# Layer 0's attention: four heads in four column strips, softmax sums by GpSimd and TensorE

## What was changed

A tile index now runs over the four heads first: a row is the four tiles (j = 0 to 3) of one u. Once per row, for the row before, TensorE visits four column strips, one head in each, for both chunks. The column of ones is gone: for most rows GpSimd adds two rows of exponentials tile by tile into `esum`, and TensorE sums these over the partitions with a 128x32 block of ones (`pair_sums`); in the last group and the second half of the one before it TensorE sums the exponentials directly (`direct0`). The sums stand in PSUM on the partitions where they are needed: VectorE inverts them there (128x512), ScalarE copies the output, GpSimd scales it, and the way through device memory goes. The score banks become three of 512 columns, one exponential per chunk; the banks of the maxima become three. `qp` gets a third buffer.

```diff
-        OB0 = (6, 7)
-        st_bank = lambda u: 2 + 2 * (u % 2)
+        OB0, RB0 = 6, 7
+        st_bank = lambda c: 3 + c % 3
...
         def tile0(b, g, j, u):
 
-            return b * NT0 + (g * GT + j * UT + u)
-
-        def head0(b, g, j):
-
-            return b * H0 + (g * R0 + j)
+            return b * NT0 + (g * GT + u * R0 + j)
+
+        def chunk0(b, g, j, u, i):
+
+            return 2 * tile0(b, g, j, u) + i
+
+        def round0(b, g, u, i):
+
+            return b * (KV0 * C0) + g * C0 + 2 * u + i
+
+        def pair0(b, g, p):
+
+            return b * NPAIR + 2 * g + p
+
+        def direct0(g, u):
+
+            return g == KV0 - 1 or (g == KV0 - 2 and u >= 2)
...
         def item_bank(g, k):
 
-            return SB0 + (g * NI0 + k) % 2
+            n = g * NI0 + k
+            return SB0 + n % 2 if n < NE0 else SB0 + (n - NE0) % 3
 
         def ahead0(g, i):
 
-            if i < 10:
-                q, first, second, third = g + 1, [2 * i + 12], [2 * i + 13], []
-            elif i == 10:
-                return [], [], [(g + 2, 0)] if g + 2 < KV0 else []
-            else:
-                q = g + 2
-                first, second, third = [([], [1], [2]), ([3], [4], [5]), ([6], [7], []), ([8], [9], []), ([10], [11], [])][i - 11]
-            return [[(q, k) for k in ks] if q < KV0 else [] for ks in (first, second, third)]
+            places = [2 * i + 12, 2 * i + 13]
+            return [(g + 1 + k // NI0, k % NI0) for k in places if g + 1 + k // NI0 < KV0]
...
                 def scores0(g, j, u):
 
-                    n = tile0(b, g, j, u)
                     if j == 0 and u == 0:
                         pe.wait_ge(m_packed[g % 2], b * (KV0 // 2 * 16) + (g // 2 + 1) * 16)
-                    pe.wait_ge(exp0_done, n + GT + 1)
                     for i in range(2):
-                        c = 2 * u + i
-                        mm = pe.matmul(ps[:, st_bank(u) + i, :], kp[0:NK0 + 2, g % 3, c * P:(c + 1) * P],
-                                       qp[0:NK0 + 2, g % 2, j, :], start=True, stop=True)
-                    mm.then_inc(st_ready, 1)
-
-                def pv0(g, j, u):
-
-                    if u == 0:
-                        pe.wait_ge(o0_free, head0(b, g, j) + (H0 + 1))
-                        if j == 0:
-                            pe.wait_ge(vx_ready, b * KV0 + g + 1)
-                    n = tile0(b, g, j, u)
-                    pe.wait_ge(exp0_done, n + (GT + 3))
-                    parts = 1 if u == 0 else 2
-                    for h in range(parts):
-                        q = slice(h * T // parts, (h + 1) * T // parts)
-                        for i in range(2):
-                            o = ps[i * VR:i * VR + VO, OB0[j % 2], q]
-                            mm = pe.matmul(o, vx[:, g % 2, 2 * u + i, 0:VO], ex[:, (g * GT + j * UT + u) % RX0, i * T:(i + 1) * T][:, q],
-                                           start=u == 0, stop=u == UT - 1, skip_group_check=True)
+                        c, n = 2 * u + i, chunk0(b, g, j, u, i)
+                        pe.wait_ge(exp0_done, n + 1)
+                        pe.matmul(ps[:, st_bank(n - 2 * b * NT0), :], kp[0:NK0 + 2, g % 3, c * P:(c + 1) * P],
+                                  qp[0:NK0 + 2, g % 3, j, :], start=True, stop=True).then_inc(st_ready, 1)
+
+                def strip(j):
+                    return slice(j * HD0, (j + 1) * HD0)
+
+                def pv0(g, u, i):
+
+                    first, last = u == 0 and i == 0, u == UT - 1 and i == 1
+                    if first:
+                        pe.wait_ge(vx_ready, b * KV0 + g + 1)
+                        pe.wait_ge(ones0_laid, 1)
+                        if b * KV0 + g > 0:
+                            pe.wait_ge(o0_free, b * KV0 + g)
+                    if first and direct0(g, u):
+                        pe.wait_ge(inv0_done, b * KV0 + g)
+                    pe.wait_ge(exp0_done, chunk0(b, g, R0 - 1, u, i) + 4)
+                    for j in range(R0):
+                        e = ex[:, (tile0(b, g, j, u) - b * NT0) % RX0, i * T:(i + 1) * T]
+                        mm = pe.matmul(ps[strip(j), OB0, :], vx[:, g % 2, 2 * u + i, :], e, start=first, stop=last, skip_group_check=True)
+                    if direct0(g, u):
+                        for j in range(R0):
+                            e = ex[:, (tile0(b, g, j, u) - b * NT0) % RX0, i * T:(i + 1) * T]
+                            mm = pe.matmul(ps[strip(j), RB0, :], ones0[:, :], e, start=first, stop=last, skip_group_check=True)
                     mm.then_inc(pv0_done, 1)
 
+                def pair_sums(g, p):
+
+                    pe.wait_ge(pair_added, R0 * (pair0(b, g, p) + 1))
+                    if p == 0:
+                        pe.wait_ge(ones0_laid, 1)
+                        if b * KV0 + g > 0:
+                            pe.wait_ge(inv0_done, b * KV0 + g)
+                    for i in range(2):
+                        for j in range(R0):
+                            mm = pe.matmul(ps[strip(j), RB0, :], ones0[:, :], esum[:, j, i * T:(i + 1) * T],
+                                           start=p == 0 and i == 0, stop=p == 1 and i == 1, skip_group_check=True)
+                    mm.then_inc(pair_used, 1)
+
 
                 wait_acc(A_Q0 + 8)
-                pe.wait_ge(vx_ready, b * KV0 + 1)
-                pending = []
                 for g in range(KV0):
                     for i in range(GT):
-                        first, second, third = ahead0(g, i) if g + 1 < KV0 else ([], [], [])
-                        stream0(first)
-                        scores0(g, i // UT, i % UT)
-                        stream0(second)
-                        pending.append((g, i // UT, i % UT))
-                        if i % 2 == 1 and len(pending) > LAG0:
-                            for n in range(2):
-                                pv0(*pending.pop(0))
-                        stream0(third)
-                for step in pending:
-                    pv0(*step)
-
+                        u, j = divmod(i, R0)
+                        scores0(g, j, u)
+                        if g + 1 < KV0:
+                            stream0(ahead0(g, i))
+                        if g == KV0 - 2 and i == 15:
+                            pair_sums(g, 0)
+                        if j == R0 - 1 and (g > 0 or u > 0):
+                            for half in range(2):
+                                pv0(*((g, u - 1) if u > 0 else (g - 1, UT - 1)), half)
+                        if g < KV0 - 2 and i == 15:
+                            pair_sums(g, 0)
+                        if 0 < g < KV0 - 1 and i == 7:
+                            pair_sums(g - 1, 1)
+                for i in range(2):
+                    pv0(KV0 - 1, UT - 1, i)
...
                 def exp0(g, j, u):
 
-                    n = tile0(b, g, j, u)
-                    k = st_bank(u)
-                    s = ps[:, k:k + 2, :].rearrange("p a n -> p (a n)")
-                    sc.wait_ge(st_ready, n + 1)
-                    i = g * GT + j * UT + u
-                    if i >= RX0:
-                        sc.wait_ge(pv0_done, n - RX0 + 1)
-                    sc.activation(ex[:, i % RX0, :], s, ACT.Exp).then_inc(exp0_done, 1)
-
-                def low_out0(g, j):
-
-                    sc.wait_ge(pv0_done, tile0(b, g, j, UT - 1) + 1)
-                    sc.wait_ge(sum0_stored[j % 2], sum0_count(b, g, j) - 32)
-                    sc.copy(low0[0:VR + VO, j % 2, :], ps[0:VR + VO, OB0[j % 2], :]).then_inc(low0_out, 1)
+                    n = tile0(b, g, j, u) - b * NT0
+                    row = g * UT + u - 2
+                    if row >= 0:
+                        sc.wait_ge(pv0_done, round0(b, *divmod(row, UT), 1) + 1)
+                    if row >= 0 and not direct0(*divmod(row, UT)):
+                        sc.wait_ge(pair_added, R0 * pair0(b, row // UT, row % UT // 2) + j + 1)
+                    for i in range(2):
+                        c = chunk0(b, g, j, u, i)
+                        sc.wait_ge(st_ready, c + 1)
+                        sc.activation(ex[:, n % RX0, i * T:(i + 1) * T], ps[:, st_bank(c - 2 * b * NT0), :], ACT.Exp).then_inc(exp0_done, 1)
+
+                def out0(g):
+
+                    sc.wait_ge(pv0_done, round0(b, g, UT - 1, 1) + 1)
+                    sc.copy(act[:, g, :], ps[:, OB0, :]).then_inc(o0_free, 1)
...
                     for i in range(GT):
-                        exp0(g, i // UT, i % UT)
-                        if i % UT == 0 and g * R0 + i // UT >= 2:
-                            low_out0(*divmod(g * R0 + i // UT - 2, R0))
-                low_out0(KV0 - 1, R0 - 2)
+                        exp0(g, i % R0, i // R0)
+                        if i == 4 and g > 0:
+                            out0(g - 1)
                 for t in range(2):
                     sc.wait_ge(act0_done, b * KV0 + t + 1)
                     a_split(t, G_WO0 + t)
-                low_out0(KV0 - 1, R0 - 1)
```

(134 more changed lines are left out.)

## The program it belongs to

```python
x = _rmsnorm(_layernorm(x), ln_w)                  # 512 queries, 1024 context rows, float32
q = x @ wq.T   # 32 heads of 32
k = ctx @ wk.T; v = ctx @ wv.T                     # 8 key/value heads, each used by 4 query heads
scores = einsum('bhqd,bhkd->bhqk', q, k) / sqrt(32)
attn = softmax(scores, axis=-1)
out = einsum('bhqk,bhkd->bhqd', attn, v)
x = x + out.reshape(B, 512, 1024) @ wo.T
```

## Where the time went without the edit

| What | Value |
|---|---|
| median of 3 runs | 3579.4 us (3578.32 to 3580.08) |
| profiled execution, its own time | 3576.93 us |
| its span | 3575.1 us |
| busy, whole span: TensorE / VectorE / ScalarE / GpSimd | 97% / 51% / 44% / 22% |
| 190 to 370 us (five groups, batch 0): TensorE / VectorE / ScalarE / GpSimd busy | 176.22 / 126.36 / 88.77 / 10.07 us |
| granted TensorE clock in that stretch | 1.00 |

### One profiled run, no edit

How to read it: one execution, slowest core, us unless ns; L and a number is a source line. 1 busy time by engine, 2 the same in 40 slices (tenths; PEclk the granted TensorE clock), 3 DMA queues, 4 the chain that set the end, 5 groups by cost and what they waited for, 6 DMA issues and landing times.

```text
span 3575.1 us, 44023 instructions
## 1 busy us (share of the span) xinstructions
PE 3481.3 (97%) x17312; PEld 2719.4 (76%) x17312; DVE 1827.2 (51%) x2492; ACT 1565.1 (44%) x2231; POOL 802.0 (22%) x424
## 2 busy tenths in 40 slices
PE   7999999999999999999989999999999999999998
PEld 6655678788888888887776556787888888888876
DVE  5767333355355455454457763234554554544544
ACT  3344522455455455454323445224554554544542
POOL 4100343201201201201441004432012022022023
PEclk9999999999999999999999999999999999999999
DMA  5211233312212212101252113343121121121012
GB/s 162 64 38 42 96 121 134 115 33 60 68 27 68 60 27 69 59 22 33 79 172 59 40 37 104 116 150 101 27 68 60 27 74 54 27 74 54 21 39 77
DMA packets 223070, 246.52 MB, mean 69 GB/s; under 512 B 48624, under 2 KB 157168, under 8 KB 222832
## 3 DMA queue, kind: packets, MB, share of 16 engines
q1 hardware_dynamic: 222864, 243.71, 22.7%
HBM read 197.77 MB, written 33.29 MB: 65 GB/s over the span
## 4 chain that ended last, share of the span: by engine, by line
PE 88%; DVE 6%; ACT 2%; DMA 2%; POOL 1%; issue 1%; SPq 1%; DVEq 0%; ACTq 0%
PE ps L728 22%; PE ps L730 21%; PE ps L729 21%; PE ps L858 9%; PE ps L886 7%; PE ps L817 5%; PE ps L869 2%; DVE half L1584 2%; ACT e L1271 1%; DMA graw<-in_w_kv_dram 1%; DVE nmax L1728 1%; POOL gl L1347 1%; PE ps L792 1%; DVE act L1504 1%; POOL cl L1347 0%
## 5 line engine op out<-in xcount | busy, mean ns | idle before, releaser
L1124 ACT ACTIVATE ph<-ps 128x512 fp32r<-128x512 f32 x768 | 459.2, 598 | 759.4 <-PE ps L858 759.3
L1483 DVE TENSOR_TENSOR pl<-ps,ph 128x512 fp32r<-128x512 f32 x768 | 511.5, 685 | 324.6 <-ACT ph L1124 323.2
L1728 DVE TENSOR_REDUCE nmax<-ps 128x1 f32<-128x1536 f32 x256 | 449.9, 1758 | 389.1 <-PE ps L730 388.8
L1347 POOL TENSOR_TENSOR gl<-graw,gh 128x1024 fp32r<-128x1024 f32 (+1 forms) x204 | 422.0, 2069 | 763.7 <-ACT gh L1124 763.5
L1124 ACT ACTIVATE gh<-graw 128x1024 fp32r<-128x1024 f32 (+1 forms) x204 | 188.4, 923 | 678.4 <-PE ps L730 654.1
L1347 POOL TENSOR_TENSOR qwl<-qraw,qwh 128x1024 fp32r<-128x1024 f32 x64 | 154.3, 2411 | 1427.7 <-ACT qwh L1124 1427.7
L858 PE MATMUL ps<-ident,e 128*128 128x128 f32 x3072 | 457.9, 272 | 0.9 <-ACT e L1271 0.9
L858 PEld LDWEIGHTS ps<-ident,e 128*128 128x128 f32 x3072 | 380.8, 140 | 101.8 <-issue 1.8
L1271 ACT ACTIVATE e<-ps,nmax 128x1536 f32<-128x1536 f32 x256 | 394.2, 1540 | 115.2 <-DVE nmax L1728 115.2
L1584 DVE TENSOR_REDUCE half<-ps 128x1 f32<-128x512 f32 x512 | 350.8, 690 | 159.1 <-PE ps L817 153.1
L1195 ACT ACTIVATE ex<-ps 128x1024 f32<-128x1024 f32 x256 | 259.6, 1024 | 262.4 <-PE ps L869 262.4
(11 more groups left out here) (176 smaller groups left out, 5573.6 us busy)
## 6 DMA issues: line engine op xcount, KB each, us to landing
graw<-in_wo_dram SPq DMA_DIRECT2D x80, 512.0 KB, 3.5
qraw<-in_wq_dram SPq DMA_DIRECT2D x64, 512.0 KB, 4.9
craw<-in_ctxT_dram SPq DMA_DIRECT2D x32, 512.0 KB, 3.6
rb<-inv1s SPq DMA_DIRECT2D x64, 256.0 KB, 4.0
graw<-in_w_kv_dram SPq DMA_DIRECT2D x48, 256.0 KB, 2.6
graw<-in_wq_dram SPq DMA_DIRECT2D x16, 512.0 KB, 4.6
qp<-qh SPq DMA_DIRECT2D x128, 64.0 KB, 2.0
graw<-in_wbase_dram SPq DMA_DIRECT2D x16, 512.0 KB, 3.5
```

What stands on the lines that cost most here:

```text
L1124: return sc.activation(o, i, ACT.Copy, scale=scale)
L1347: return po.tensor_tensor(o, i, h.bitcast(F32), ALU.subtract)
L1483: return v.tensor_tensor(o, i, h.bitcast(F32), ALU.subtract)
L1728: v.tensor_reduce(nmax[:, j % 2, t:t + 1], ps[:, s_bank(j, t):s_bank(j, t) + 3, :].rearrange("p a n -> p (a n)"), X, ALU.max, negate=True) ...
```

## Measured

Change in run time: +2.3%.

| | Before | After |
|---|---|---|
| median, same chip | 3579.2 us (4 runs) | 3659.9 us (4 runs, 3659.34 to 3664.97) |
| ratio after / before | | 1.0229, 95% interval 1.0211 to 1.0246 |
| span of the profiled execution | 3575.1 us | 3658.2 us |
| layer 0's attention, batch 0: first score matmul to first output-projection matmul | 130.6 to 407.5 = 276.9 us | 130.7 to 447.1 = 316.4 us |

The attention of one batch element became 39.5 us longer. Twice that is 79 us, nearly the whole difference of the spans (83 us). The forecast was 3604 us: the direction came, and the change was three times the size.

The account below looks back on a forecast made before the run. TensorE bounded layer 0's attention before; with one esum buffer every second row goes at GpSimd's pace. Two rows take 19.1 us instead of 18.0, +1.1 x 24 = +26 us, end groups cancelling: 3604 us, range 3555 to 3690.

Parts of the forecast that it names:

- one buffer for the pair sums: Layer 0's attention: adds of a pair wait for TensorE's sums of the pair before, the next row's exponentials for those adds.
- GpSimd's pace: Every second row from group 1 on: one 128x1024 add takes GpSimd 2.4 us, three adds 7.3 us.
- the row that waits: Every second row from group 1 on: adds 7.3, exponential 0.6, last scores and maxima 0.9, values 1.9, together 10.7 us.
- 19.1: Two rows of layer 0's attention after the change: 10.7 us plus 8.4 us for the row after it.
- The 18.0 us: Two rows of layer 0's attention before the change, from which the forecast counts +1.1 us x 24 = +26 us.
- The first and the last group: Per batch, the first group gains some 10 us without the wait; the last loses as much by direct sums and late exponentials.
- the 4.6 us for the scores and maxima of a row: TensorE's share of each four-tile row beside the value and sum stretches: 2 x 4.6 in two rows without waits.
- Four strips overlap: Value matmuls: if four strips overlap as two do, a row needs one 1.9 us stretch, not two; otherwise time passes 3700 us.
- The way to the other side: GpSimd's adds keep ahead of exponentials, rows stay TensorE-bound, time falls to about 3500 us; faster overall was given 0.27.
- hidden in the row that waits: VectorE's 128x512 reciprocal, estimated at 3 to 4 us, hides in the slow row.
- the 14.9 us that the prediction gave for rows without waits: Two rows of layer 0's attention without waits: about 2 x 4.6 + 3 x 1.9 = 14.9 us.

## Review

### Why the prediction was right in direction and wrong in size

**The main cause, as forecast: one buffer for the pair sums.** The prediction said that every second row (four tiles, one per head) would wait for GpSimd's adds. GpSimd's adds of a pair of rows could not begin before TensorE had used the sums of the pair before, and the next row's exponentials waited for them. Between 190 and 370 us GpSimd waited 72.5 us for TensorE, the exponentials 47.8 us for GpSimd's adds, and TensorE was busy for 152.9 us of 180 where it had been busy for 176.2. With a second set of pair sums and nothing else changed, the kernel took 3567.9 us instead of 3659.9: all of the slowdown of 81 us came back, and beside the kernel before on its own chip (3577.4 us) it was 10 us faster. With two sets, and the inverse cut to 64 of its 512 columns, a row of the kind that waits took 6.6 us, against up to 13.2. So neither the four strips nor the speed of GpSimd's adds caused the loss, but the order that the single buffer forces.

**GpSimd's pace was priced right.** The prediction took 2.4 us for an add of 128x1024 from another operation of this size; the adds took 2.36 us. The Trainium skill (GPSIMD Engine Reference, 3.1 Elementwise — side-by-side cycle accounting) gives 4497 ns for a float32 add of 2048 elements per partition; half of it, an estimate of 2.25 us, agrees with the trace to about 5%.

**The step that failed: the row that waits was priced at full clock.** The prediction made it from three adds and an exponential (7.9 us), the last scores and maxima (0.9) and the value matmuls (1.9): 10.7 us, with no term for the clock. It took 12.3 to 13.2. In a row of 255.21 - 242.03 = 13.2 us the adds and the exponential came as priced, 250.06 - 242.03 = 8.0 us; the scores and maxima behind them took 251.63 - 250.06 = 1.6 us instead of 0.9, and the value matmuls 255.21 - 251.63 = 3.6 us instead of 1.9. The granted clock of this last stretch was 0.50, that is 1.2 instead of 2.4 GHz, where TensorE had been busy for 6.29 of the 9.60 us before it; from 190 to 370 us it was 0.82. The Trainium skill (TensorE: Matmul & The Clock Gate, What's actually happening) says that the throttled state is the default and that activity releases it; the trace agrees, with a granted clock of 1.00 from 190 to 370 us before the change and 0.82 after it. One run shows the clock's part in the loss directly: when the changed kernel made some maximum matmuls several times over in that wait, the granted clock was 1.00, such a row took 10.8 us, and the kernel took 3625.9 us, 34 us less for more work.

**The sum closes.** From 189.13 to 316.21 us, six pairs of rows took (316.21 - 189.13) / 6 = 21.2 us each, where the prediction had 19.1. 2.1 us in 24 pairs are 50 us of the 56 by which 3604 fell short of 3659.9. The visits that these figures are read from, in the kernel before (line 886) and in the changed one (line 828):

```profile
159.96 1.92 PE L886 MATMUL ps<-ex,vx 128*33 128x512 f32 x12
...
342.35 1.92 PE L886 MATMUL ps<-ex,vx 128*33 128x512 f32 x12
...
189.13 3.25 PE L828 MATMUL ps<-ex,vx 128*32 128x512 f32 x16
...
316.21 2.86 PE L828 MATMUL ps<-ex,vx 128*32 128x512 f32 x16
```

Three smaller things lie under this sum. The 18.0 us that the prediction took for two rows of the kernel before came from one stretch between two visits; over five whole groups they took (342.35 - 159.96) / 10 = 18.2 us, so the forecast was some 6 us too long there. The first and the last group, which the prediction let cancel, did not quite: the attention of batch 0 became 39.5 us longer, the twelve pairs that wait make 12 x (21.18 - 18.24) = 35 of these, and about 4 us are left for the two groups. And the 4.6 us for the scores and maxima of a row stood without a reason, where the prediction's own reading of the kernel before gave 5.2; that they took 4.7 is luck as far as the prediction shows.

**Four strips overlap, as was supposed.** Sixteen instructions for four heads and two chunks took 1.9 us, what two strips had taken for half of the work, so a row needed one such stretch for its values instead of two. In the kernel with two sets of pair sums the buffers of the four strips have different names, and its trace shows the four starting at 206.53, 206.53, 206.54 and 206.55 us and the next four 0.43 us later. The Trainium skill (TensorEngine Tiling (Array Packing), Key Properties) says that different tiles of the array load and multiply in parallel; these starts agree.

**The way to the other side was real, and was called too cheap.** The prediction said that with adds that keep ahead of the exponentials the time would fall to about 3500 us. With two sets it was 3567.9. The 3.35 us inverse, which the prediction rightly took to be hidden in the row that waits, then comes out of hiding: it stops the maxima for 3.1 us once in a group, the clock falls, and that row takes 12.7 us. With the inverse cut to 64 columns (the rest of the sums left unscaled) and two sets, the kernel took 3524.8 us, and two rows took the 14.9 us that the prediction gave for rows without waits. The same cut in the changed kernel itself changed nothing, 3661.2 us: the inverse is no cause of the measured slowdown.

**What stays open.** The 3524.8 us with two sets and the short inverse are still 25 us above 3500; a part, 13 us or more, lies in the pair of rows that holds the inverse and the joining of the maxima (16.2 to 17.9 us instead of 14.9, five times per batch). The kernel whose sums TensorE makes directly in every row, which needs no buffer for adds, took 3619.4 us in one run: its ordinary pairs of rows took 16.5 us, the row that holds the inverse 12.2 instead of 8.3. An inverse in smaller pieces, spread over a group's steps, was not tried.

### What to carry to other kernels

When an engine hands work to a slower one and takes it back, look for the buffer between them: with one, the slower engine cannot run behind the faster one. Here three of the four adds of a pair, 3 x 2.36 = 7.1 us, lay in TensorE's way in every pair of rows that waits, although GpSimd was busy for only 83 of 180 us. A wait of TensorE in the middle of its work is to be priced with what comes after it at half speed: here a row that took 6.6 us without the wait took 10.8 us with it at full clock, and 13.2 us at the clock that was granted. And a long operation of another engine that is hidden in one wait is the next limit once that wait is gone.

### What the runs showed of the hardware

- The clock went down in rows that TensorE spent partly idle: value matmuls that take 1.92 us took 3.64 us behind waits of 1.95 us and less for exponentials, tile after tile (granted clock 0.73 over such a row up to its values, 0.50 in the value stretch at its end), and behind one wait of 3.09 us for VectorE. Redundant matmuls in the gap kept the clock at 1.00 and paid for themselves: 3625.9 us instead of 3659.9.
- VectorE's inverse of 128x512 took 3.35 us and of 128x64 0.55 us, that is (3.35 - 0.55) / 448 = 6.3 ns per column, where a maximum over 512 columns takes 0.69 us. From the 253 ns of 16 columns the prediction had estimated 3 to 4 us.
- Four strips of 32 columns in float32 took 1.9 us for 16 instructions of 512 columns, as long as two strips took for half of that work.
